# Layer norms, a convolution tap and softplus steps moved from VectorE to ScalarE and GpSimd in a one-core decoder block

**Trace summary.** How to read it: one execution, slowest core, us unless ns; L and a number is a source line. 1 busy time by engine, 2 the same in 40 slices (tenths; PEclk the granted TensorE clock), 3 DMA queues, 4 the chain that set the end, 5 groups by cost and what they waited for, 6 DMA issues and landing times.

```text
span 1129.7 us, 11877 instructions
## 1 busy us (share of the span) xinstructions
PE 868.4 (77%) x4144; PEld 597.4 (53%) x4144; DVE 844.5 (75%) x1097; ACT 368.8 (33%) x1039; POOL 324.7 (29%) x190
## 2 busy tenths in 40 slices
PE   2287447679876677789976768799976888989798
PEld 1153135445565456445565547355764665657676
DVE  4799898788978996788978995779769953342532
ACT  1455523234622321234522321234412221433121
POOL 4023321012323673012232773012225750010032
PEclk9689655799997998899988898899977989999899
DMA  8057700112102232311102233212012324120152
GB/s 278 3 215 291 289 1 1 57 56 63 50 1 66 70 93 83 107 58 62 38 1 65 72 93 103 84 56 65 21 35 72 93 66 140 56 66 20 43 162 61
DMA packets 43994, 91.98 MB, mean 81 GB/s; under 512 B 8032, under 2 KB 19552, under 8 KB 43328
## 3 DMA queue, kind: packets, MB, share of 16 engines
q1 hardware_dynamic: 43936, 91.23, 24.7%
HBM read 76.02 MB, written 15.20 MB: 81 GB/s over the span
## 4 chain that ended last, share of the span: by engine, by line
DVE 42%; PE 39%; issue 7%; ACT 3%; POOL 2%; DMA 1%; SPq 0%; DVEq 0%; ACTq 0%; POOLq 0%
PE bank L1202 15%; DVE h L968 9%; PE bank L1323 9%; DVE v L953 4%; PE bank L1448 4%; DVE region L1031 4%; DVE da L960 3%; DVE v L962 3%; DVE h L945 2%; PE bank L1336 2%; PE bank L1372 2%; DVE region L1058 2%; DVE region L1059 2%; PE bank L1361 1%; PE bank L1427 1%
## 5 line engine op out<-in xcount | busy, mean ns | idle before, releaser
L1202 PE MATMUL bank<-x_hi,w_hl 128*128 128x512 f32 x752 | 274.2, 425 | 26.1 <-DVE region L1058 26.1
L1202 PEld LDWEIGHTS bank<-x_hi,w_hl 128*128 128x128 f32 x752 | 147.8, 197 | 70.4 <-issue 39.4
L516 POOL TENSOR_TENSOR y<-y,h 128x1024 f32<-128x1024 f32 x58 | 147.4, 2542 | 89.7 <-DVE h L968 82.3
L1323 PE MATMUL bank<-region,n_mat 128*64 128x512 f32 x512 | 125.2, 634 | 40.6 <-DVE region L1031 40.6
L529 POOL TENSOR_TENSOR region<-region 128x512 f32<-128x512 f32 x52 | 100.5, 1932 | 191.9 <-ACT region L576 191.9
L1202 PE MATMUL bank<-x_lo,w_hl 128*128 128x512 f32 x376 | 151.8, 404 | 0.0
L523 POOL TENSOR_TENSOR region<-region,sm_s 128x512 f32<-128x512 f32 x32 | 38.6, 1205 | 383.5 <-DVE sm_s L1049 383.5
L968 DVE TENSOR_TENSOR_SCAN h<-da,v 128x1024 f32<-128x1024 f32 x64 | 146.7, 2292 | 2.2
L576 ACT ACTIVATE region<-bank 128x512 f32<-128x512 f32 x116 | 69.3, 597 | 237.6 <-PE bank L1323 140.5
L1031 DVE TENSOR_TENSOR region<-bank,rope_q 128x1024 f32<-128x1024 f32 x96 | 115.6, 1221 | 23.5 <-PE bank L1202 18.7
L1202 PE MATMUL bank<-bc_parts,sel_bc 96*128 96x512 bf16 x128 | 47.1, 450 | 88.6 <-DVE h L945 82.8
(11 more groups left out here) (170 smaller groups left out, 1326.9 us busy)
## 6 DMA issues: line engine op xcount, KB each, us to landing
w_hl<-w_split SPq DMA_DIRECT2D x52, 512.0 KB, 3.9
w_hl<-w_split SPq DMA_DIRECT2D x32, 768.0 KB, 4.3
w<-in_w SPq DMA_DIRECT2D x52, 128.0 KB, 2.2
w_split<-w_hl SPq DMA_DIRECT2D x8, 768.0 KB, 3.6
x<-in_w SPq DMA_DIRECT2D x13, 256.0 KB, 4.9
x_raw<-in_x SPq DMA_DIRECT2D x4, 512.0 KB, 4.7
region<-in_wq SPq DMA_DIRECT2D x1, 2048.0 KB, 10.5
w_split<-x_hi SPq DMA_DIRECT2D x4, 512.0 KB, 4.8
```

Source lines behind the costliest of these rows:

```text
L516: nc.gpsimd.tensor_tensor(y[:, :, :], y[:, :, :], h[:, n % SLOTS], ALU.add).then_inc(s["y_add"], 1)
L1202: last = mm(b, l, r, start=i_ == 0, stop=i_ == len(pairs) - 1)
L1323: last = mm(r2[hd * DC:(hd + 1) * DC, :], n_mat[:, p, c, blk, :], prod[:, tile, c, :], start=i_ == 0, stop=i_ == len(todo) - 1)
```

**Timings so far.**

- median of 3 runs: 1131.41 us (1130.24 to 1133.71)
- the profiled execution, its own time: 1131.56 us
- its span in the profile: 1129.7 us
- TensorE matmul busy: 868.4 us (77%)
- VectorE busy: 844.5 us (75%)
- ScalarE busy: 368.8 us (33%)
- GpSimd busy: 324.7 us (29%)
- chain that ended last: VectorE 42%, TensorE 39%, issue 7%, ScalarE 3%, GpSimd 2%

**Reference program.**

```python
# state-space part, x already normed
xc = conv_depthwise(x, conv_w, taps=4, causal) + conv_b
xc = silu(xc)
proj = xc @ x_proj_w.T                       # dt_raw (128), B (16), C (16)
dt = softplus(dt_raw @ dt_proj_w.T + dt_proj_b)
log_dA = maximum(dt[..., None] * A, LOG_EPS)
dBx = dt[..., None] * B_ssm[:, :, None, :] * xc[..., None]
log_dBx = log(maximum(dBx, 1e-38))
h = exp(a_star + cumlogsumexp(log_dBx - a_star))   # 16 states per channel
y = einsum('bts,btds->btd', C_ssm, h) + D_param * xc
...
x = x + ssm(_layernorm(x))
x = x + xattn(_layernorm(x), ctx_512)        # 16 heads, q rotated, latent keys
x = x + ffn(_layernorm(x))                   # top 2 of 8 experts + shared
```

**Patch.** VectorE now stops at the scale and the shift of each layer norm, and ScalarE applies them. ScalarE also takes the last tap of the convolution with its bias, two casts of the split of B and C, |z|, 1 + e - 1, -e/4 + 1/3, and D times xc, with which y now begins. Five passes of softplus (two sums of the compensation, a product of the series, the sum of both branches, and dt times xc) go to GpSimd, except for group 0, where VectorE keeps them. All 16 products h times C are added to y on GpSimd (15 before, 13 in the fill), and the pass that added D times xc on VectorE is gone. The steps of the front stand at other pairs and tiles, the folds of the fill at other units. The latent-query products wait for two of the three rotated tiles at their start, and for the third in the middle, where they waited for all three.

```diff
-UNITS = [1, 1, 1, 0, 1, 1, 1, 0, 1, 1, 0, 1, 1, 1, 1, 1, 1, 1, 1, 0, 0, 0, 0, 0]
+UNITS = [1, 1, 0, 1, 0, 1, 1, 1, 1, 1, 0, 1, 1, 1, 1, 1, 1, 1, 1, 0, 0, 0, 0, 0]
...
-FRONT = [["ln"], ["conv"], ["silu"], ["split"], ["abs"], ["log1p"], [], ["series"]]
-DT_AT = 8
-FILL_FRONT = {1: "ln", 3: "conv", 5: "silu", 7: "split", 9: "abs", 11: "log1p", 12: "series", 13: "dt"}
+TAIL_C, TAIL_LN = 8, 10
+FRONT = [["ln"], [], ["conv"], ["silu"], ["split"], ["third_part"], [], []]
+SERIES_AT, DT_AT = 8, 10
+FILL_FRONT = {0: "ln", 5: "conv", 6: "silu", 9: "split", 10: "third_part"}
 X3_EARLY = 1
...
 SM_MAX, SM_N = 1, 2
-FOLD_Q = (3, 3, 3, 3, 2, 2)
-FOLD_P = {11: 1, 12: 1, 13: 2, 14: 2, 15: 2}
+FOLD_Q = (3, 3, 3, 2, 2, 2, 1)
+FOLD_P = {11: 1, 13: 2, 14: 2, 15: 3}
 assert sum(FOLD_Q) == H and sum(FOLD_P.values()) == HP
...
-W13_AT = {1: 2, 2: 2, 3: 2, 4: 2, 5: 2, 6: 2, 7: 1}
+W13_AT = {4: 1, 5: 2, 6: 2, 7: 2, 8: 2, 9: 2, 10: 2}
 assert sum(W13_AT.values()) == MT
...
+        def soft_c(eng, E_, g):
+            e, c, w = sp_e[:, :, :], sp_c[:, :, :], u[g % 2][:, :, :]
+            eng.wait_ge(*s.at("act_w", (g + 1) * 2))
+            E_.tensor_tensor(w, e, w, ALU.subtract).then_inc(s["softplus"], 1)
+            eng.wait_ge(*s.at("softplus", g * SP_N + 1))
+            eng.wait_ge(*s.at("act_ln", g + 1))
+            E_.tensor_tensor(c, c, w, ALU.add).then_inc(s["softplus"], 1)
+        def soft_u(eng, E_, g):
+            series = u[g % 2][:, :, :]
+            eng.wait_ge(*s.at("act_q", g + 1))
+            E_.tensor_tensor(series, series, sp_e[:, :, :], ALU.mult).then_inc(s["softplus"], 1)
+        def soft_sum(eng, E_, g):
+            eng.wait_ge(*s.at("softplus", g * SP_N + SP_MASK))
+            E_.tensor_tensor(sp_c[:, :, :], sp_c[:, :, :], u[g % 2][:, :, :], ALU.add).then_inc(s["softplus"], 1)
+        def soft_out(eng, E_, g):
+            eng.wait_ge(*s.at("softplus", g * SP_N + SP_DT))
+            E_.tensor_tensor(u[g % 2][:, :, :], dt_[g % 2][:, :, :], xc[g % 2][:, :, :],
+                             ALU.mult).then_inc(s["softplus"], 1)
...
                 last = n - 2
-                if 1 <= last <= NS - 3:
+                if 0 <= last <= NS - 3:
                     pool.wait_ge(*s.at("unit", (g * NS + n - 1) * UNIT_N + 4))
                     add_y(g, last)
             def add_y(g, n):
                 pool.wait_ge(*s.at("hc", g * NS + n + 1))
-                pool.wait_ge(*s.at("y_add", y_base(g) + n - 1))
+                if n:
+                    pool.wait_ge(*s.at("y_add", y_base(g) + n))
+                else:
+                    pool.wait_ge(*s.at("y_init", (g + 1) * KD))
                 nc.gpsimd.tensor_tensor(y[:, :, :], y[:, :, :], h[:, n % SLOTS], ALU.add).then_inc(s["y_add"], 1)
...
+                if further:
+                    front_c(g + 2)
                 for m in range(MT):
+                    if further and m == 2:
+                        front_u(g + 2)
                     if ahead and m == TAIL_LN:
                         rstd(1, g + 1)
+                    if further and m == SERIES_AT + 2:
+                        front_sum(g + 2)
+                    if further and m == DT_AT + 1:
+                        front_out(g + 2)
...
+            def normed(k, g, x, xn, part_=0):
+                n = g * LN_PARTS[k] + part_
+                act.wait_ge(*s.at(f"ln{k + 1}", (n + 1) * ln_out(k)))
+                for t in range(part_ * TT // LN_PARTS[k], (part_ + 1) * TT // LN_PARTS[k]):
+                    nc.scalar.activation(xn[:, t, :], x[:, t, :], ACT.Identity, bias=ln_s[k][:, 2, t:t + 1],
+                                         scale=ln_s[k][:, 1, t:t + 1]).then_inc(s[f"act_xn{k + 1}"], 1)
             def front_conv_in(g, k):
                 act.wait_ge(*s.at("pe_x1t", g * KD + k + 1))
-                evict(conv_in[:, k, :, TAPS - 1:], front_ps(g)[0][k][:, :].rearrange("p (b t) -> p b t", b=NB),
-                      "act_conv_in")
+                src = front_ps(g)[0][k][:, :].rearrange("p (b t) -> p b t", b=NB)
+                nc.scalar.activation(u[g % 2][:, k, :].rearrange("p (b t) -> p b t", b=NB), src, ACT.Identity,
+                                     bias=conv_b[:, k:k + 1],
+                                     scale=conv_w[:, k, TAPS - 1:TAPS]).then_inc(s["act_tap"], 1)
+                evict(conv_in[:, k, :, TAPS - 1:], src, "act_conv_in")
...
+            def front_casts(g):
+                act.wait_ge(*s.at("bc_split", g * SPLIT_N + 1))
+                nc.scalar.activation(bc_parts[g % 2][32:64, :], bc_r[32:64, :], ACT.Copy).then_inc(s["bc_split"], 1)
+                nc.scalar.activation(bc_hi[64:96], bc_r[64:96, :], ACT.Copy).then_inc(s["bc_split"], 1)
             def front_z(g, k):
                 act.wait_ge(*s.at("pe_z", g * KD + k + 1))
-                nc.scalar.activation(dt_[g % 2][:, k, :], front_ps(g)[2][k][:, :], ACT.Identity,
+                z = front_ps(g)[2][k][:, :]
+                nc.scalar.activation(dt_[g % 2][:, k, :], z, ACT.Identity,
                                      bias=dt_b[:, k:k + 1]).then_inc(s["act_z"], 1)
+                act.wait_ge(*s.at("bc_split", (g + 1) * SPLIT_N))
+                nc.scalar.activation(sp_e[:, k, :], z, ACT.Abs, bias=dt_b[:, k:k + 1]).then_inc(s["act_abs"], 1)
             def front_log(g):
-                act.wait_ge(*s.at("softplus", g * SP_N + SP_M))
-                nc.scalar.activation(sp_e[:, :, :], sp_e[:, :, :], ACT.Exp).then_inc(s["act_e"], 1)
+                e, c, w = sp_e[:, :, :], sp_c[:, :, :], u[g % 2][:, :, :]
+                act.wait_ge(*s.at("act_abs", (g + 1) * KD))
+                nc.scalar.activation(e, e, ACT.Exp, scale=-1.0).then_inc(s["act_e"], 1)
                 act.wait_ge(*s.at("act_e", g + 1))
-                nc.scalar.activation(u[g % 2][:, :, :], sp_e[:, :, :], ACT.Ln, bias=1.0).then_inc(s["act_ln"], 1)
+                nc.scalar.activation(w, e, ACT.Copy, bias=1.0).then_inc(s["act_w"], 1)
+                act.wait_ge(*s.at("act_w", 2 * g + 1))
+                nc.scalar.activation(w, w, ACT.Copy, bias=-1.0).then_inc(s["act_w"], 1)
+                nc.scalar.activation(c, e, ACT.Ln, bias=1.0).then_inc(s["act_ln"], 1)
+            def front_third(g):
+                act.wait_ge(*s.at("softplus", g * SP_N + SP_C))
+                nc.scalar.activation(u[g % 2][:, :, :], sp_e[:, :, :], ACT.Copy, bias=1 / 3,
+                                     scale=-1 / 4).then_inc(s["act_q"], 1)
+            def init_y(g):
+                act.wait_ge(*s.at("xc_ready", g + 1))
+                act.wait_ge(*s.at("pe_yt", g))
+                for k in range(KD):
+                    nc.scalar.activation(y[:, k, :], xc[g % 2][:, k, :], ACT.Copy,
+                                         scale=d_par[:, k:k + 1]).then_inc(s["y_init"], 1)
...
+                    normed(0, 1, x_raws[1], xn1)
+                if n in (3, 4):
+                    front_conv_in(1, n - 3)
+                if n == 6:
+                    front_tanh(1)
+                if n == 8:
+                    front_dt_raw(1)
+                if n == 9:
+                    front_bc(1)
+                if n == 10:
+                    front_casts(1)
+                if n in (11, 12):
+                    front_z(1, n - 11)
+                if n == 12:
+                    front_log(1)
+                if n == 14:
+                    front_third(1)
...
+                if ahead:
+                    init_y(g + 1)
                 for n in states(PRE, ahead):
...
+                    if further and p == 1:
+                        normed(0, g + 2, x_raws[g % 2], xn1)
...
+                    normed(2, g, x2, xn3, j)
                     act.wait_ge(*s.at("pe_x3t", 2 * g + j + 1))
...
+                    if further and m == 1:
+                        front_third(g + 2)
+                    if ahead and m == TAIL_LN:
+                        normed(1, g + 1, x1, xn2)
...
                 step.link(V.tensor_tensor(w[:, 1, ts], w[:, 2, ts], w[:, 1, ts], ALU.mult))
-                for t in tiles:
-                    step.mark(V.tensor_scalar(xn[:, t, :], x[:, t, :], mv[:, t, 0:1], w[:, 1, t:t + 1],
-                                              ALU.subtract, ALU.mult))
+                step.mark(V.scalar_tensor_tensor(out=w[:, 2, ts], in0=mv[:, ts, 0], scalar=-1.0, in1=w[:, 1, ts],
+                                                 op0=ALU.mult, op1=ALU.mult))
...
-                        i_ = conv_in[:, k, :, j:j + SEQ]
                         if j:
                             dve.wait_ge(*conv.at(KD * (j - 1) + k + 1))
-                            conv.mark(V.scalar_tensor_tensor(out=o, in0=i_, scalar=conv_w[:, k, j:j + 1], in1=o,
-                                                             op0=ALU.mult, op1=ALU.add))
-                        else:
-                            conv.mark(V.tensor_scalar(o, i_, conv_w[:, k, 0:1], conv_b[:, k:k + 1],
-                                                      ALU.mult, ALU.add))
```

(169 more changed lines are left out.)

47 lines of the change are left out of this document (24 added, 23 removed).

**Estimate beforehand.** VectorE and TensorE were taken to hold the end in turns (42% and 39% of the chain). Gains of 28 us (fronts), 25 (latent waits), 8 (fill) and 3 (tails) sum to 64, to about 1068 us, 8 in 10 between 1038 and 1102.

**Effect.** The kernel now needs 2.8% less time.

The changed kernel takes 1099.89 us (median of 4 runs, 1097.86 to 1101.97), 0.972 of the time before (95% interval 0.9695 to 0.9745), so 31 us less (1131.26 us before, median of 4 runs of the same comparison). The forecast was 1068 us, 63 us less, with 1102 us as the upper end of its range: the direction came as forecast, the size is half.

A forecast was written before the change was run, and what follows sets the result against it.

The forecast's parts named there:

- the wait by tile of the latent products: Latent products starting on two of three rotated tiles: about 1.2 us per pair in most of 32 pairs, 25 us gained.
- The fill: Fill before body 0: VectorE loses the second front's passes, but a 16.44 us stretch also hangs on folds and loads; 8 us.
- the front in bodies 0 and 1: Bodies 0 and 1: about 20 us per group of front work leaves VectorE, 13 to 15 us gained each, 28 us.
- GpSimd's contention: Bodies 0 and 1: five more GpSimd passes per group slow some of VectorE's, so not all 20 us come back.
- one pair of rows (1225 against 2217 ns): Two VectorE passes of the same shape, the slower where GpSimd adds to y at the same time: 1225 and 2217 ns.
- The tails: Tails of the bodies: shorter because y needs no last pass, 3 us gained.
- The other side: GpSimd falls behind, the scan waits for y slots, ScalarE's queue delays decays and norms: about 1140 us; slower overall 0.06.

**Why the prediction was right in direction and too large.**

**The main cause of the gain is the wait by tile of the latent products.** Put alone into the kernel before, it gives 1107.74 us, 22.5 of the 31 us. Of these, 18 us lie in the attention stretches, and the same 18 us are lost when it alone is undone in the changed kernel; another 4 us lie in a stretch of body 2 that varies by 5. The forecast gave this part 25 us, from 40.6 us of waits and one pass of 1.2 us per pair. The traces show 0.9 us per pair where nothing but TensorE and these waits hold the pace (body 3: 79.3 to 72.7 us over seven pairs), 0.4 to 0.7 us where scan units run between the pairs. So the mechanism was right, and its size 7 us too large.

**The fill** was forecast at 8 us and gave 10.6. With the wait by tile these two make nearly all of the gain. The forecast left open whether folds and loads or VectorE's list bring it. With the folds and loads back at their old units the fill still ends at 202.7 us, so it was not the folds. What is left is VectorE's lighter list there (busy 156.2 us in place of 177.8) and the new order of the front's steps; neither was tried by itself.

**The failed step is the front in bodies 0 and 1**: 28 us were forecast there, on the reading that a front costs a body 21 to 24 us, about what its passes take on VectorE, that about 20 us of them leave VectorE, and that GpSimd's contention takes back a third. The measured gain is nothing: with the wait by tile alone these bodies last 246.1 and 248.5 us, with the whole change 247.0 and 248.6.

The step failed in two places.

- **VectorE's time is not the body's time.** Before the change, VectorE is busy 38.7 us longer in body 0 than in body 2, which holds no front, but the body is only 21.5 us longer; the forecast took the two as equal. With the five softplus passes back on VectorE, and the rest of the change kept, VectorE is 11.9 us less busy in body 0 than with the wait by tile alone, and the body is 4.5 us shorter; with those passes left out altogether, 18.7 us less busy and 7.7 us shorter. So each us taken off VectorE gave about 0.4 us, and not one. One reason shows in attention, where both parts of the change act: TensorE is busy for 80.6 of 82.6 us there in body 0 of the changed kernel, so a lighter list could gain at most 2 us more.
- **The move to GpSimd lost more than it gave.** The five softplus passes on GpSimd cost 8.7 us per body: left out, the kernel takes 1080.75 us. In most expert tiles GpSimd's addition to y falls under VectorE's PSUM passes; one more GpSimd pass of 2.34 us put GpSimd beside VectorE's floors and scan, which grew from 0.68, 0.68 and 2.29 us to 2.65, 1.77 and 4.31. With the five passes back on VectorE the kernel takes 1089.34 us, and from the start of the eighth pair to their end the bodies last what they did before the change (158.9 and 159.3 us), where the change had made them 164.4 and 164.9. The move lost 10 us.

Together, in bodies 0 and 1: the lighter list without the move gives 10.6 us over the wait by tile alone, the move takes 11.7 back. The lighter list did shorten attention, by 4.5 and 6.4 us over the wait by tile alone, and the longer stretch behind it ate that up.

The forecast did allow for contention, as a third of the gain, by one pair of rows (1225 against 2217 ns). The second of these is a mean: of its four passes one ran alone (1.22 us), two beside GpSimd's gate product (2.20 us) and one beside an addition to y (3.25 us). It priced the pass that meets GpSimd, and not what a longer GpSimd list does to the passes of VectorE that follow in that tile.

The four series passes are no further cause of the growth. They take 10.7 us behind expert tile 8, where TensorE waits for VectorE, and left out they give back 8.5 and 8.8 us per body (1082.04 us); but before the change four dt passes took 9.9 us at that tile, three of them on the chain.

The Trainium skill has the rule, in "SBUF — State Buffer", section "SBUF: two separate sides": VectorE passes with two SBUF inputs or in a two-port mode and GpSimd's passes take one port pair as an exclusive lock for a whole instruction, and "the other fully blocks". The trace agrees: a 128x4 product of 0.16 us lasted 2.32 us beside a GpSimd pass of 2.36 us, while passes with a PSUM operand kept their 1.21 us. The Trainium skill's "Perfetto Trace Analysis", section "Optimizing Scalar/DVE Operations", warns that offloading between these two engines might not help. The runs agree: here it cost 10 us of 1100.

**The tails**, forecast at 3 us, show nowhere: body 2, which has a tail and no front, lasts 218.7 us with the wait by tile alone and 222.3 with the whole change, and varies by more than 3 us.

**The other side** that the forecast named, GpSimd falling behind until the scan waits for its y slots, did not come: GpSimd slowed the scan by running beside it and not by being late, and the sum stayed positive. The measured time lies within the forecast's range, but only 2 us below its upper end, and not because the fronts gave what was forecast.

**Open**: why the stretch from the eighth pair on got only 3.2 us shorter in body 0 where VectorE had 10.3 us less to do (121.3 us busy without GpSimd's softplus, 131.6 with the wait by tile alone); how much of the gain in attention each ScalarE part brought (norms, tap, casts, |z|); and what ScalarE's longer list costs ahead of the third norm. None was tried by itself.

**What to carry to other kernels.**

In this kernel an elementwise pass with two SBUF operands was not free on GpSimd beside a busy VectorE: price such a move by what it does to the VectorE passes beside it, and first look whether the two lists still interleave (GpSimd under PSUM passes) once it is added. Wait for the operand that a matmul reads, not for the whole batch: one moved semaphore wait gave more than all the moved work. Where work is moved off a busy engine, read how much of it held up the end, in which stretch it leaves and in which it arrives; a busy share tells none of these.

**What was not expected of the hardware.**

A scan of 128x1024 takes 2.29 us as a rule; in three of 64 cases in the changed kernel it started while GpSimd was in a 128x1024 pass and took 4.31 us. When the scan is first, GpSimd's gate product is the one that grows, from 1.27 to 2.94 us. The five passes took 11.8 us on GpSimd in a body (2.34 to 2.37 us each) against 7.0 us on VectorE.
